# Merging the attention and feed-forward blocks of a transformer layer without fences between them

## The edit

The attention block and the feed-forward block become one block, and the stage between them and the fences go. The rows of `X1` are quantised in place by `front` on VectorE instead of being loaded again; rounding is done by adding and subtracting a large constant. For half 1 this happens while TensorE works at the dense projection of half 0, followed by the ternary blocks 0 and 1; for half 0 it happens between the first gate and value tiles. The order of these tiles changes (half 1 is now `X`), the dense projection uses four PSUM banks instead of eight and a ring of 6 weight tiles instead of 16, and the buffers in SBUF lie elsewhere. In `moments` the order is by operation and no longer by row tile. The diff, cut to its core:

```diff
-        self.attn()
-        self.p4_ffn_a()
-        self.ffn()
+        self.attn_ffn()
...
-        self.XT, self.YT = [0, 1, 2, 3], [4, 5, 6, 7]
+        self.XT, self.YT = [4, 5, 6, 7], [0, 1, 2, 3]
...
+        def load_dense(e):
+            if e < self.NDW:
+                gp.wait_ge(f["wom"], 64 * 3 + 48 + e + 1)
+            else:
+                gp.wait_ge(f["wom"], 256 + 4 * (e - self.NDW + 1))
+            gp.dma_start(self.WO[e % self.NDW].ap(), self.wo.ap()[e // 16, e % 16]
+                         ).then_inc(f[f"dw_ld{e % self.NDW}"], 16)
...
+        for e in range(self.NDW):
+            load_dense(e)
         store_x1(1)
-        for w in range(16, 32):
-            load_x(w)
-            if w % 4 == 3 and w < 28:
-                for c in range(16):
-                    load_wo(16 * (w // 4 + 1) + c)
+        for oc in range(4):
+            for qt in range(4):
+                load_x(16 + 4 * oc + qt)
+            for c in range(16):
+                e = 16 * oc + self.NDW + c
+                if e < 64:
+                    load_dense(e)
         store_x1(0)
-        gp.wait_ge(f["x1_st0"], 64)
-        gp.wait_ge(f["x1_st1"], 64)
...
+    def front_transpose(self, te, k):
+        f = self.at
+        te.wait_ge(f["fq"], k + 1)
+        for half in range(2):
+            if k >= 1:
+                te.wait_ge(f["fe"], 2 * (k - 1) + half + 1)
+            elif half == 0:
+                te.wait_ge(f["x1"], 16)
+            else:
+                te.wait_ge(f["avt"], 32)
+            psb = self.BK[6 + half].bitcast(BF16)
+            for i in range(8):
+                c = 8 * half + i
+                last = te.transpose(psb[:, i * 128:(i + 1) * 128],
+                                    self.AQ[2 * (k // 4) + k % 2].ap()[:, c * 128:(c + 1) * 128],
+                                    self.C_idb.ap())
+            last.then_inc(f["ft"], 1)
+    FRONT_AT = {6: 0, 8: 1, 11: 2, 14: 3}
+    def dense_tensor(self, te):
+        f = self.at
         for oc in range(4):
             for c in range(16):
-                e = 64 + 16 * oc + c
-                te.wait_ge(f[f"wo_ld{c}"], 16 * (e // 16 + 1))
+                e = 16 * oc + c
+                te.wait_ge(f[f"dw_ld{e % self.NDW}"], 16 * (e // self.NDW + 1))
                 if oc == 0:
                     te.wait_ge(f["avt"], 17 + c)
-                if oc == 1 and c == 0:
-                    te.wait_ge(f["x1"], 16)
                 for qt in range(4):
-                    if c == 0 and oc >= 2:
-                        te.wait_ge(f["x1"], 16 + 4 * (oc - 2) + qt + 1)
-                    te.matmul(self.BK[4 * (oc % 2) + qt], self.AVT[0].ap()[:, c, qt * 128:(qt + 1) * 128],
-                              self.WO[c].ap(), start=(c == 0), stop=(c == 15)
+                    if c == 0 and oc >= 1:
+                        te.wait_ge(f["x1"], 16 + 4 * (oc - 1) + qt + 1)
+                    te.matmul(self.BK[qt], self.AVT[0].ap()[:, c, qt * 128:(qt + 1) * 128],
+                              self.WO[e % self.NDW].ap(), start=(c == 0), stop=(c == 15)
                               ).then_inc(f["wom"], 1)
+                if oc == 0 and c in self.FRONT_AT:
+                    self.front_transpose(te, self.FRONT_AT[c])
...
+    def front_evac(self, sc, k):
+        f = self.at
+        q = (self.XT + self.YT)[k]
+        for half in range(2):
+            sc.wait_ge(f["ft"], 2 * k + half + 1)
+            sc.copy(self.A1T.ap()[:, 8 * half:8 * half + 8, q * 128:(q + 1) * 128],
+                    self.BK[6 + half].bitcast(BF16).rearrange("p (a c) -> p a c", a=8)
+                    ).then_inc(f["fe"], 1)
...
+    def residuals(self, v, oc):
+        for qt in range(4):
+            self.project_add(v, 16 + 4 * oc + qt)
+        for qt in range(4):
+            self.project_bias(v, 16 + 4 * oc + qt)
...
+    def front(self, v, k):
+        f = self.at
+        q = (self.XT + self.YT)[k]
+        row = self.X1[q // 4].ap()[:, q % 4, :]
+        col = lambda t: t.ap()[:, q:q + 1]
+        v.wait_ge(f["nw_ld"], 16 * (k // 4 + 1))
+        v.wait_ge(f[f"x1_st{q % 4}"], 16 * (k // 4 + 1))
+        v.scalar_tensor_tensor(row, row, col(self.ST1_mu), self.NWR_[k // 4].ap(),
+                               ALU.subtract, ALU.mult).then_inc(f["fr"], 1)
+        v.wait_ge(f["fr"], 7 * k + 1)
+        v.tensor_reduce(col(self.RMX), row, AX.X, ALU.max, apply_absolute_value=True
+                        ).then_inc(f["fr"], 1)
+        v.wait_ge(f["fr"], 7 * k + 2)
+        v.tensor_scalar(col(self.RMX), col(self.RMX), 1e-5, None, ALU.max, ALU.bypass
+                        ).then_inc(f["fr"], 1)
+        v.wait_ge(f["fr"], 7 * k + 3)
+        v.reciprocal(col(self.SC2), col(self.RMX)).then_inc(f["fr"], 1)
+        v.tensor_tensor(col(self.SO2), col(self.ST1_al), col(self.RMX), ALU.mult
+                        ).then_inc(f["fr"], 1)
+        v.wait_ge(f["fr"], 7 * k + 5)
+        v.tensor_scalar(col(self.SC2), col(self.SC2), 127.0, None, ALU.mult, ALU.bypass
+                        ).then_inc(f["fr"], 1)
+        v.tensor_scalar(col(self.C1c), col(self.SO2), self.V_sgv.ap()[:, 0:1], 1.0 / 127.0,
+                        ALU.mult, ALU.mult)
+        v.wait_ge(f["fr"], 7 * k + 6)
+        v.tensor_scalar(row, row, col(self.SC2), MAGIC, ALU.mult, ALU.add).then_inc(f["fr"], 1)
+        v.wait_ge(f["fr"], 7 * k + 7)
+        if k >= 2:
+            v.wait_ge(f["ft"], 2 * (k - 1))
+        v.tensor_scalar(self.AQ[2 * (k // 4) + k % 2].ap(), row, -MAGIC, None,
+                        ALU.add, ALU.bypass).then_inc(f["fq"], 1)
...
-        self.GV = [(b, q) for h in (X, Y) for b in (0, 1) for q in h]
+        self.GV = [(0, q) for q in X] + [(1, q) for q in X[:2]] + [(0, q) for q in Y]
+        self.GV += [(1, q) for q in X[2:] + Y]
         self.GV += [(b, q) for b in range(2, 14) for q in X + Y]
-        self.GV += [(b, q) for b in (14, 15) for q in X] + [(b, q) for q in Y for b in (14, 15)]
-        self.gvpos = {bq: p for p, bq in enumerate(self.GV)}
+        self.GV += [(14, q) for q in X + Y[:1]] + [(15, q) for q in X + Y[:1]]
+        self.GV += [(b, q) for q in Y[1:] for b in (14, 15)]
...
-        for i in range(4):
-            self.TERN_AT[i] += [(1, 4 * i + k) for k in range(4)]
-            self.TERN_AT[12 + i] += [(2, 4 * i + k) for k in range(4)]
-            self.TERN_AT[112 + i] += [(15, 4 * i + k) for k in range(4)]
+        for c in range(16):
+            self.TERN_AT[10 + c * 6 // 16].append((2, c))
+            self.TERN_AT[112 + c * 5 // 16].append((15, c))
...
+            if k == 0:
+                sy.wait_ge(self.at["wom"], 256)
+            if k == 36:
+                sy.wait_ge(self.at["wom"], 512)
+                sy.dma_start(self.NWR_[1].ap(), self.nw_rep.ap()).then_inc(self.at["nw_ld"], 16)
...
+    FRONT_Y = {5: 4, 6: 5, 7: 6, 9: 7}
+    QUANT_Y = {1: 4, 2: 5, 4: 6, 5: 7}
+    def gv_banks(self, p):
+        i = 2 * ((p + 2) % 3)
+        return self.BK[i], self.BK[i + 1]
...
+            if p in self.FRONT_Y:
+                self.front_transpose(te, self.FRONT_Y[p])
+            if p < 3:
+                te.wait_ge(self.at["x1"], 32)
+            else:
                 te.wait_ge(f["hm"], p - 2)
-            psv, psg = self.BK[2 * (p % 3)], self.BK[2 * (p % 3) + 1]
+            if q not in seen:
+                seen.add(q)
+                te.wait_ge(self.at["fe"], 2 * (self.XT + self.YT).index(q) + 2)
+            psv, psg = self.gv_banks(p)
...
+        self.moments(v, 1)
+        for k in range(4):
+            self.front(v, k)
+        self.residuals(v, 0)
+        v.wait_ge(self.at["ft"], 8)
+        terns(0, range(16))
+        terns(1, range(6))
+        self.residuals(v, 1)
+        terns(1, range(6, 16))
+        self.residuals(v, 2)
+        self.residuals(v, 3)
...
+            if p == 0:
+                self.moments(v, 0)
+            if p in self.QUANT_Y:
+                self.front(v, self.QUANT_Y[p])
...
```

More of the change, by code:

```diff
@@ L114, in __init__ @@
         self._sem_cms = []
-        for name in ["LD", "CR", "DV", "AC", "AE", "PE", "GP", "ST", "Y", "VH",
-                     "L0", "L1", "L2", "L3", "X0", "X1", "G0", "G1",
-                     "S0", "S1", "Y0", "Y1", "H0", "H1"]:
+        for name in ["LD"]:
             cm = nc.semaphore(name)
@@ L121, in __init__ @@
             self.cnt[name] = 0
[L123 to L139, removed]
     def fence_block(self, name="fence"):
@@ L144, in _ @@
             def _(sy):
-                for s in self.DMA_SEMS + ["DV", "AC", "AE", "PE", "CR", "VH"]:
-                    if self.cnt[s]:
-                        sy.wait_ge(self.sems[s], self.cnt[s])
+                sy.wait_ge(self.sems["LD"], self.cnt["LD"])
     def inc(self, name, n=16):
@@ L599, in _ @@
                 self.proj_vector(v)
-    NWO = 16
+    NDW = 6
     def attn_alloc(self):
@@ L611, in attn_alloc @@
             name, [128] + shape, dt, offset=self.base + int(kb * 1024))
```

(169 more changed lines are left out.)

148 lines of the change are left out of this document (12 added, 136 removed).

## The computation

```python
x = x + attention(layernorm(x))          # L0_attn: 16 heads of 128, causal, float32
x = x + ffn(layernorm(x))                # L0_ffn

def attention(X):
    Xn = layernorm(X) * ln_g + ln_b
    Q, K, V = heads(Xn @ Wq + bq), heads(Xn @ Wk + bk), heads(Xn @ Wv + bv)
    A = softmax(causal(Q @ K.T / sqrt(128)))
    return merge(A @ V) @ Wo + bo        # the dense output projection

def ffn(x):
    h = rmsnorm(x) * norm_w
    value, gate = split(quant(h) @ ternary(w_gv).T)     # w_gv: 16384 x 2048
    h = value * silu(gate)
    return x + quant(h) @ ternary(w_out).T              # w_out: 2048 x 8192
# quant: each row rounded to 255 levels of its largest absolute value
# ternary: weights rounded to -1, 0, 1 times their mean absolute value
```

## The kernel as it stood

| what | before |
|---|---|
| median of 3 runs | 4777.66 us |
| runs | 4773.61, 4777.66, 4875.6 us |
| profiled execution, and its span | 4774.6 us, 4773.1 us |
| spans of the eight cores | 4762.4 to 4773.1 us |
| busy: TensorE, VectorE, ScalarE, GpSimd | 90%, 40%, 26%, 10% |
| mean granted TensorE clock, core 5 | 0.953 |

### Profiler output for the unedited kernel

How to read it: one execution, slowest core, us unless ns; L and a number is a source line. 1 busy time by engine, 2 the same in 40 slices (tenths; PEclk the granted TensorE clock), 3 DMA queues, 4 the chain that set the end, 5 groups by cost and what they waited for, 6 DMA issues and landing times. The chain is left out here.

```text
span 4773.1 us, 54767 instructions; the slowest of 8 cores (4762.4 to 4773.1 us)
## 1 busy us (share of the span) xinstructions
PE 4282.6 (90%) x18434; PEld 2016.7 (42%) x18434; DVE 1913.8 (40%) x2901; ACT 1263.9 (26%) x2141; POOL 466.4 (10%) x756
## 2 busy tenths in 40 slices
PE   6999999999999979999999995169999997666998
PEld 3444444444444435555555442024444443332443
DVE  6310001110111114444333213666777775377666
ACT  4444434333434414444322100100100011250000
POOL 0011111111211100000011120001111110000000
PEclk9999999999999989999999997579999998799999
DMA  4186669567767632222144432155555554386554
GB/s 151 54 237 195 189 178 255 155 180 210 214 176 216 194 108 67 70 70 75 45 119 119 128 99 82 53 177 168 193 190 190 191 193 161 130 268 194 173 176 140
DMA packets 317011, 737.89 MB, mean 155 GB/s; under 512 B 30656, under 2 KB 112832, under 8 KB 310464
## 3 DMA queue, kind: packets, MB, share of 16 engines
q1 hardware_dynamic: 231488, 430.25, 30.7%
q0 software_dynamic: 85248, 304.14, 20.6%
HBM read 641.99 MB, written 92.27 MB: 154 GB/s over the span
## 5 line engine op out<-in xcount | busy, mean ns | idle before, releaser
L1255 PE MATMUL PS_SC<-WT,A1T 128*128 128x512 bf16 x1376 | 533.5, 388 | 44.3 <-DVE WT L1374 44.3
L399 PE MATMUL PS_SC<-XH,RING 128*128 128x512 bf16 x1792 | 546.4, 380 | 17.3 <-DVE XL L520 16.9
L1256 PE MATMUL PS_SC<-WT,A1T 128*128 128x512 bf16 x1376 | 533.9, 388 | 0.0
L449 ACT ACTIVATE ABS<-ABS 128x1024 f32<-128x1024 f32 x384 | 404.2, 1054 | 233.9 <-DMA ABS<-wgv 161.7
L515 DVE SCALAR_TENSOR_TENSOR RING<-RAW,RING 128x512 bf16<-128x512 f32 x176 | 121.2, 692 | 841.0 <-ACT RING L421 840.9
L399 PE MATMUL PS_SC<-XL,RING 128*128 128x512 bf16 x896 | 340.7, 380 | 0.0
L797 PE MATMUL PS_D<-PT,VS 128*128 128x512 f32 (+3 forms) x768 | 309.6, 493 | 34.1 <-ACT PT L874 28.5
L774 PE MATMUL PS_SC<-KS,QS 128*128 128x512 f32 (+1 forms) x640 | 308.6, 596 | 26.5 <-ACT P L864 14.9
L1374 DVE SCALAR_TENSOR_TENSOR WT<-WRAW,V_sgv,M 128x1024 bf16<-128x1024 f32 x256 | 318.4, 1279 | 0.0
L1264 PE MATMUL PS_SC<-TW,A2TX 128*128 128x512 bf16 x1024 | 270.1, 388 | 48.1 <-DVE TW L1453 44.1
L399 PE MATMUL PS_SC<-RING,XH 128*128 128x512 bf16 x1024 | 305.8, 379 | 0.0
(11 more groups left out here) (221 smaller groups left out, 6433.6 us busy)
## 6 DMA issues: line engine op xcount, KB each, us to landing
ABS<-wgv POOLq DMA_DIRECT2D x256, 512.0 KB, 6.0
WRAW<-wgv SPq DMA_DIRECT2D x256, 512.0 KB, 4.3
ERAW<-wout SPq DMA_DIRECT2D x320, 256.0 KB, 2.7
ABS<-wout POOLq DMA_DIRECT2D x128, 512.0 KB, 5.9
RAW<-wqkv SPq DMA_DIRECT2D x176, 256.0 KB, 5.7
WO<-wo POOLq DMA_DIRECT2D x128, 256.0 KB, 3.8
HMID<-HM POOLq DMA_DIRECT2D x128, 256.0 KB, 2.7
HQ<-HMID SPq DMA_DIRECT2D x64, 512.0 KB, 4.8
```

The costliest lines, as they stand in the source:

```text
L399: last = te.matmul(self.bank(p, b), lhsT, rhs, start=(c == 0 and m == 0), stop=(c == 15 and m == 2))
L449: sc.activation(self.ABS[k % 4].ap(), self.ABS[k % 4].ap(), ACT.Abs, accum_out=self.PARTS.ap()[:, k:k + 1]).then_inc(f["ab"], 1)
L1255: te.matmul(psv, lhsT, wt[:, c, 0:512], start=(c == 0), stop=(c == 15))
L1256: last = te.matmul(psg, lhsT, wt[:, c, 512:1024], start=(c == 0), stop=(c == 15))
```

## Timing with the edit

The edit saved 4.6% of the run time.

| what | before | after |
|---|---|---|
| median of 4 runs | 4776.62 us | 4588.29 us |
| runs after that the ratio uses | | 4551.38 and 4557.03 us |
| ratio, with its 95% interval | | 0.9536 [0.9509, 0.9564] |
| span of the profiled execution, slowest core | 4773.1 us | 4549.9 us |
| middle of the eight cores' spans | 4768.1 us | 4545.2 us |

From here on the spans of profiled executions are compared.

The account below looks back on a forecast made before the run. TensorE's needs bounded the gain: of 370 us after the projection 131 remain, so 239 us are removed at most. Less 8 us of transposes and 23 us of stalls, that gave 208 us, so 4570 us, between 4548 and 4602.

Parts of the forecast that it names:

- The bound: Behind the dense projection, 131 of 370 us remain for 607 gate and value matmuls, so at most 239 us are removed.
- 8 us of transposes: Added on TensorE: the 128 transposes of quantised rows, about 8 us at the full clock.
- The stalls: Waits still expected in the changed kernel, at a bank release, from crowded VectorE work and at the handover: 23 us subtracted.
- the wait at a bank release: In the projection, 22 ternary chunks and residual adds on VectorE against 54 us of matmuls: a stall of 4 to 10 us.
- the time of a ternary chunk beside the projection: On VectorE, 2.3 us each with the projection's own loads, against 2.0 us before; 51 us for 22.
- the handover: A stall counted apart from the bank release and the crowded VectorE work: 2 us.
- the crowding: Second half's row tiles and third ternary block, crowded between VectorE's other work: perhaps 10 us more.
- The way to a slower kernel: Scattered waits drop the projection's granted clock to 0.5, doubling its 219 us: about 4790 us; chance of slower 0.01.

## Afterwards

### Why the prediction was right, and which of its steps were not

The kernel went from 4776.62 us to 4551.38 and 4557.03 us; 4570 us had been forecast, within 4548 to 4602. The main cause, stated outright: TensorE, on which the end depends, had 178 us behind the dense projection in which it was busy for 16.67 us while VectorE quantised eight row tiles, and then 192 us for 607 matmuls that take 131 us at full pace. The change takes nearly all of this stretch away: at 3400 us it is 212 us ahead. It does so in two ways. The stage itself became shorter, and what is left of it runs beside matmuls.

**The parts, each measured.** By the middle of the eight cores' spans:

| kernel | span | step |
|---|---|---|
| before | 4768.1 us | |
| changed, but all row tiles and ternary block 0 behind the projection, block 1 in the first four tiles | 4640.2 us | 128 us |
| the same with the row tiles beside matmuls | 4605.0 us | 35 us |
| the change, with the ternary blocks beside the projection too | 4545.2 us | 60 us |

The split holds for this order of adding the parts: the old, longer stage was never run beside matmuls, and there its length might have cost much less. The first step contains the new order of the last tiles: with the old order put back, the gate and value stage took 994.1 us instead of 978.4 on core 0. That leaves about 112 us for the stage that was removed and replaced. TensorE's own waits between 2930 and 3400 us agree: they fell from 203.6 us (154.8 for quantised rows, 44.3 for ternary weights, 4.5 for the copies of the transposed rows) to 92.1 us (62.3 and 29.8), by 111.5 us. The smaller ring of projection weights, the four PSUM banks and the new order in `moments` are in all these changed kernels and were not put back alone.

**What made the stage shorter.** A row tile took 18.6 us from start to start before (2958.94 to 3089.16 us for seven) and 8.2 us in the changed kernel with nothing overlapped. Of these 10 us, 4.6 are passes: with four long passes instead of six put into the kernel before, it ran at 0.9873 [0.9808, 0.9939] of its time, 33 us less by the middle of the cores. Most of the rest is waiting: VectorE stood idle for 54.3 us until rows came back from HBM, 17.0 us for the first tile and about 5 us for each other, whose load waited until the tile before was done. That reload was not undone by itself in a run, so its part of about 54 us is read from the trace; what remains of the 112 us, some 25 us, would fall to fences and the start of the stage and was not separated. The two passes that went, a compare and an add of two tensors, took 2.29 us each on 2048 columns, while the one that replaced the three roundings took 1.23 us. The Trainium skill, page "VectorE: DVE Perf Modes", section "The perf-mode tier table (the rule you actually need)", gives 1227 ns for `tensor_copy` and `tensor_scalar` on float32 in SBUF at 2048 elements and 2293 ns for `tensor_tensor`. The trace agrees closely: the cast and the pass that adds the constant took 1227 ns, the pass that multiplies by a column of scales 1281 to 1286 ns, and the two passes that went, which are `scalar_tensor_tensor`, 2292 ns.

**The bound held.** The prediction took all the time behind the projection that TensorE's matmuls did not need: 370 us less 131 us. It then subtracted 8 us of transposes and 23 us of stalls and came to 208 us. (The stalls that it lists, 4 to 10, 10 and 2 us, add up to 16 to 22 us and not to 23.) The lead at 3400 us is 212 us (492 more pairs of matmuls at 0.215 us each). This sum comes out the same whoever brings the gain, since it counts only TensorE's needs, as long as VectorE's work fits beside them. The transposes took 7.2 us (0.45 us for eight). So the forecast was near for a reason that its own account did not name: it put the gain down to overlap and priced neither the two passes nor the reload. Without any overlap 128 of the 223 us came.

**The stalls.** For the wait at a bank release, where the projection stands until VectorE has made 22 ternary chunks and emptied the PSUM bank, 4 to 10 us were forecast; it took 11.6 us. The step that was short is the time of a ternary chunk beside the projection: 2.3 us were estimated and 2.77 us measured, 61 us for 22 chunks. The estimate started from 2.0 us in the kernel before, but the row at 3115.64 us from which that was read is the second of the 16 chunks. The first is this one:

```profile
3113.59 1.28 DVE L1374 SCALAR_TENSOR_TENSOR WT<-WRAW,V_sgv,M 128x1024 bf16<-128x1024 f32 x1
```

From there on a chunk took 2.2 us, so 2.3 us left next to nothing for the projection's own loads. Without a wait a chunk takes 2.06 us in either kernel; the excess is waiting for weight loads, 17.4 us for the 22 chunks. With the chunks split 11, 11 and 10 over the last three quarters of the projection the wait disappeared and the first gate and value tile began 9.1 us earlier, so the cause is shown. For the second half's row tiles and the third ternary block 10 us were forecast and for the handover 2 us; TensorE waited 1.9 us and 1.6 us. A load of projection weights cost 1.6 us that had not been foreseen. In all 16.7 us instead of 23: the total came near partly by luck, as the wait at the bank was set too low and the crowding too high.

**What the prediction left out.** The diff also changes the order of the last 16 tiles, with it the place of the last ternary block and the start of the requantised hidden rows, and no term of the sum had it. Together these brought 15.7 us, which is about the distance from 4570 to the 4554 us measured. The lead was 227 us at the last gate and value matmul (4159.3 against 3932.0 us) and 223 us at the end; where these 4 us of the last stage went is open.

**The way to a slower kernel** was to be a low clock in the projection, from waits scattered through it. Granted were 0.98 there, against 1.00 before. And the clock was no large part of the gain either. In the 192 us behind the old stage TensorE was busy for 150.62 us with matmuls that take 131 us at full pace, which leaves at most some 20 us to the clock of 0.82 there. With idle matmuls that raised it to 0.94 the kernel before ran at 0.9987 [0.9953, 1.0021] of its time, though these took 35.5 us there themselves and may hide a small gain.

### What to carry to other kernels

Where one engine sets the end, its needed work at full pace plus the waits that remain gives a good sum, but it does not say which part of a change earns it: run the change without its overlap before crediting the overlap. Here, added in this order, the shorter stage was worth about 112 us and running beside the matmuls another 95 us; two passes fewer were worth 33 us of that, and the reload, by its waits in the trace, some 54. When another engine's work is put between bank releases, spread it by measured time over all of them; price one piece by its pace with the waits for its loads in it, and count the pieces in the rows from the first one. Look through a large diff for the small reordering that stands far from its title; here it was worth 15.7 us.

### What the runs showed of the hardware that was not expected

A ternary chunk whose two VectorE operations take 0.75 and 1.28 us, and which takes 2.06 us where it waits for nothing, cost 2.77 us beside the projection, where the core's DMA engines were busy for 0.84 of the time. In the kernel before a chunk of the first block cost 2.2 us with the DMA engines busy for 0.75 (3111.6 to 3147.8 us). All of the difference to 2.06 us is waiting for loads; that the other loads caused it is likely but no run took them away. And raising TensorE's granted clock from 0.50 to 0.77 and from 0.83 to 0.94 in a stretch full of waits, by matmuls that nothing reads, did not move the end at all.
